# Moving VectorE work of an attention and expert kernel to ScalarE and GpSimd, with deviations by aggregation set singly between long instructions

### What is the reference?

```python
q, k, v = proj(Wq), proj(Wk), proj(Wv)              # x (64, 256, 4) -> (256, 256)
ew, ek = exp(w_bias * mask), exp(k)
y = sigmoid(q) * (ew @ (ek * v)) / (ew @ ek)
h = layernorm(y @ out_w + out_b + flatten(x)) * ln_g + ln_b
h = concat([h, txt])                                # 384 tokens x 256
Q, K, V = layernorm(h) @ Wq.T + bq, ... + bk, ... + bv      # 16 heads of 16
C_Q, C_K = max(|Q|^2 + |L|^2 - 2 Q.L, 0), ...       # L: 64 landmark indices into K
Phi_Q, Phi_K = exp(-C_Q / 16), exp(-C_K / 16)
Y = solve(W_kernel, Phi_K^T @ [V, 1])
h = h + (Phi_Q @ Y_V / max(Phi_Q @ Y_1, 1e-10)) @ Wo.T + bo
h = h + mole(relu(mole(layernorm(h), W1, ...)), W2, ...)   # 256 -> 1024 -> 256, three experts
```

### What was edited?

VectorE gives three things away in the systems phase: `low_x` goes to GpSimd, a turn earlier than its use (so every later step has one more turn of skew); taking V out of PSUM goes to ScalarE as a plain copy, and V's bias is added to the right sides instead (`bvz`, part 2 of `right_sides`); and the waits of `low` no longer include the rounded squares. ScalarE gives the rounded copy of the squares to GpSimd, where it is an addition of zero ahead of the subtraction. The inverse deviations are made with `bn_aggr` and a shorter seed, in rows + 12 steps, and these steps are placed one at a time between longer instructions. In the second phase the woven solver steps move: before, one after each of the eight `hid` evictions and one per deviation step; now eleven after `hid[7]`, five after `low_xt`, and one in every fourth deviation step. Banks of the ring are given per job, and the bias addition in the second phase waits for the norm of two samples before. Core of the diff:

```diff
-        weights_loads += [(a[name][:, :], ins[name].broadcast_to([P, M])) for name in ("ln_g", "ln_b", "bv")]
+        weights_loads += [(a[name][:, :], ins[name].broadcast_to([P, M])) for name in ("ln_g", "ln_b")]
+        weights_loads += [(a["bvz"][h % hpc * slots:(h % hpc + 1) * slots, h // hpc, 0:DA],
+                           ins["bv"][:, h * DA:(h + 1) * DA].broadcast_to([slots, DA])) for h in range(HA)]
...
+            ve.tensor_scalar(a["bvz"][:, :, 0:DA], a["bvz"][:, :, 0:DA], t.reg[:, 1:2], None, ALU.mult)
...
-RSQRT_STEPS = 18
 RSQRT_SEED = 0x5F3759DF
 
 
-def inverse_deviation(ve, x, ST, RS, made, part, between=None):
...
-    if part == 0:
-        follow().tensor_tensor(total, ST[:, :, 1], ST[:, :, 4], ALU.add).then_inc(made.sem, 1)
-        follow(0).tensor_tensor(gap, ST[:, :, 1], ST[:, :, 4], ALU.subtract).then_inc(made.sem, 1)
-        follow(0).tensor_tensor(v, ST[:, :, 2], ST[:, :, 5], ALU.add).then_inc(made.sem, 1)
-        follow(2).scalar_tensor_tensor(out=gap, in0=gap, scalar=0.25, in1=gap, op0=ALU.mult, op1=ALU.mult)\
+def rsqrt_steps(rows):
+
+    return rows + 12
+
+
+def inverse_deviation(ve, x, ST, RS, made, n):
+
+
+
+
+    rows = ST.shape[1]
+    y, neg, v, w = (RS[:, i, :] for i in range(4))
+    MV = RS[:, 4:6, :].rearrange("p a r -> p r a")
+    if n < rows:
+        ve.bn_aggr(MV[:, n, :], ST[:, n, :]).then_inc(made.sem, 1)
+        return
+    ve.wait_ge(made.sem, made.upto(x, n - 1))
+    if n == rows:
+        ve.tensor_scalar(v, MV[:, :, 1], EPS, None, ALU.add).then_inc(made.sem, 1)
+    elif n == rows + 1:
+        ve.tensor_scalar(y.bitcast(I32), v.bitcast(I32), -0.5, float(RSQRT_SEED), ALU.mult, ALU.add)\
             .then_inc(made.sem, 1)
-        follow(2).tensor_scalar(v, v, 1.0 / M, EPS, ALU.mult, ALU.add).then_inc(made.sem, 1)
-        follow().tensor_tensor(v, v, gap, ALU.add).then_inc(made.sem, 1)
-        follow().tensor_scalar(w.bitcast(I32), v.bitcast(I32), 1, None, ALU.logical_shift_right)\
+    elif n == rows + 11:
+        ve.scalar_tensor_tensor(out=neg, in0=MV[:, :, 0], scalar=-1.0, in1=y, op0=ALU.mult, op1=ALU.mult)\
             .then_inc(made.sem, 1)
-        follow().tensor_scalar(y.bitcast(I32), w.bitcast(I32), -1, RSQRT_SEED, ALU.mult, ALU.add)\
-            .then_inc(made.sem, 1)
-    for _ in range((0, 2, 1)[part]):
-        follow().tensor_tensor(w, y, y, ALU.mult).then_inc(made.sem, 1)
-        follow().scalar_tensor_tensor(out=w, in0=w, scalar=-0.5, in1=v, op0=ALU.mult, op1=ALU.mult)\
-            .then_inc(made.sem, 1)
-        follow().scalar_tensor_tensor(out=y, in0=w, scalar=1.5, in1=y, op0=ALU.add, op1=ALU.mult)\
-            .then_inc(made.sem, 1)
-    if part == 2:
-        follow().scalar_tensor_tensor(out=neg, in0=total, scalar=-0.5, in1=y, op0=ALU.mult, op1=ALU.mult)\
-            .then_inc(made.sem, 1)
+    elif (n - rows - 2) % 3 == 0:
+        ve.tensor_tensor(w, y, y, ALU.mult).then_inc(made.sem, 1)
+    elif (n - rows - 2) % 3 == 1:
+        ve.scalar_tensor_tensor(out=w, in0=w, scalar=-0.5, in1=v, op0=ALU.mult, op1=ALU.mult).then_inc(made.sem, 1)
+    else:
+        ve.scalar_tensor_tensor(out=y, in0=w, scalar=1.5, in1=y, op0=ALU.add, op1=ALU.mult).then_inc(made.sem, 1)
...
-        order = ([("kv", 0, 1), ("kv", 1, 1), ("q", 0, 1), ("den", 0, 1), ("num", 0, 1)]
-                 + [("cq", i, 4) for i in range(CH)] + [("t", i, 4) for i in range(NT * TB)]
-                 + [("xt", 0, 3), ("xt", 1, 3)] + [("z", i, 4) for i in range(ZB)]
-                 + [("ak", 0, 3), ("ak", 1, 3), ("aq", 0, 3), ("aq", 1, 3), ("h", 0, 1)]
-                 + [("v", i, 3) for i in range(NT)] + [("ck", i, 3) for i in range(CH)])
+        order = ([("kv", 0, 2), ("kv", 1, 2), ("q", 0, 2), ("den", 0, 2), ("num", 0, 2)]
+                 + [("cq", i, 5) for i in range(CH)] + [("t", i, 5) for i in range(NT * TB)]
+                 + [("xt", 0, 4), ("xt", 1, 4)] + [("z", i, 5) for i in range(ZB)]
+                 + [("ak", 0, 4), ("ak", 1, 4), ("aq", 0, 4), ("aq", 1, 4), ("h", 0, 2)]
+                 + [("v", i, 4) for i in range(NT)] + [("ck", i, 4) for i in range(CH)])
         per = {stage: sum(1 for job in order if job[0] == stage) for stage, _, _ in order}
         ready = {s: Signal(sem("ready_" + s), n) for s, n in per.items()}
         free = {s: Signal(sem("free_" + s), n) for s, n in per.items()}
         h0_made = free["h"] = Signal(sem("h0_made"), 2)
-        ring = Ring(order, free, t.banks, own={"den": (5,), "num": (6,), "h": (7,)}, shared=range(5))
+        own = {"den": (5,), "num": (6,), "h": (7,)}
+        if solver:
+            own |= {"kv": (0, 1), "q": (2,), "cq": (3, 4), "t": (0, 1, 2), "xt": (3, 4), "z": (5,),
+                    "ak": (1, 2), "aq": (3, 4), "v": (0, 1, 2), "ck": (3, 4)}
+        ring = Ring(order, free, t.banks, own=own, shared=range(5))
...
-                act.activation(XO[0:C, x.par, :, :], X[0:C, x.par, :, :].rearrange("p l h -> p h l"), ACT.Copy)\
-                    .then_inc(xo_made.sem, 1)
+                act.wait_ge(xs_high.sem, xs_high.upto(x))
+                act.activation(XO[0:C, x.par, :, :], XS[0:C, x.par, :, :], ACT.Copy).then_inc(xo_made.sem, 1)
...
-                        act.activation(whole[:, i, :], src, ACT.Square, bias=bias[:, i:i + 1])
-                        act.activation(square[:, 0, i, :], src, ACT.Square, bias=bias[:, i:i + 1])\
-                            .then_inc(square_high[stage].sem, 1)
-                return step
+                        act.activation(whole[:, i, :], src, ACT.Square, bias=bias[:, i:i + 1])\
+                            .then_inc(squared[stage].sem, 1)
+                return step
+
+            def take_v(x):
+                for i in range(NT):
+                    act.wait_ge(ready["v"].sem, ready["v"].upto(x, i))
+                    if x.follows(2):
+                        act.wait_ge(ready["z"].sem, ready["z"].upto(x, back=2))
+                    act.activation(VA[:, x.par, i, :, 0:DA], ring.bank("v", i)[:, 0:M].rearrange("p (h d) -> p h d", h=HA),
+                                   ACT.Copy).then_inc(free["v"].sem, 1)
...
-                pipeline(act, [(1, exp_k), (1, exp_q), (3, norm2), (4, kernels_k), (0, split_x), (2, norm1),
-                               (3, take_xt), (4, kernels_q), (3, take("ak")), (3, take("aq")), (0, high_weights)],
-                         peel=6)
+                pipeline(act, [(2, exp_k), (2, exp_q), (5, kernels_k), (4, norm2), (3, norm1), (4, take_xt),
+                               (5, kernels_q), (4, take("ak")), (4, take("aq")), (0, split_x), (4, take_v), (0, high_weights)],
+                         peel=8)
...
-                        po.wait_ge(square_high[stage].sem, square_high[stage].upto(x, i))
+                        po.wait_ge(squared[stage].sem, squared[stage].upto(x, i))
                         if x.follows(1):
                             po.wait_ge(ready[used].sem, ready[used].upto(x, back=1))
+                        po.tensor_tensor(square[:, 0, i, :], whole[:, i, :],
+                                         a["zero"][:, :].broadcast_to([P, whole.shape[2]]), ALU.add)\
+                            .then_inc(square_high[stage].sem, 1)
+                        po.wait_ge(square_high[stage].sem, square_high[stage].upto(x, i))
                         po.tensor_tensor(square[:, 1, i, :], whole[:, i, :], square[:, 0, i, :], ALU.subtract)\
                             .then_inc(square_low[stage].sem, 1)
...
+            def low_x(x):
+                po.wait_ge(xs_high.sem, xs_high.upto(x))
+                if x.follows(3):
+                    po.wait_ge(h_made.sem, h_made.upto(x, back=3))
+                if x.follows(4):
+                    po.wait_ge(square_low["aq"].sem, square_low["aq"].upto(x, back=4))
+                po.tensor_tensor(XS[C:P, x.par, :, :], X[C:P, x.par, :, :].rearrange("p l h -> p h l"),
+                                 XS[C:P, x.par, :, :], ALU.subtract).then_inc(xs_low.sem, 1)
+                po.wait_ge(xs_low.sem, xs_low.upto(x))
...
-            stages = [(2, affine), (4, system), (3, low_square("ak")), (3, landmarks), (3, low_square("aq"))]
-            pipeline(po, stages + ([(0, low_weights)] if solver else []), peel=6)
+            stages = [(1, low_x), (3, affine), (5, system), (4, low_square("ak")), (4, landmarks), (4, low_square("aq"))]
+            pipeline(po, stages + ([(0, low_weights)] if solver else []), peel=8)
...
-            def stats(part):
-                def step(x):
-                    if part == 0:
+            def stats(x):
+                if not (isinstance(x.s, int) and x.s == N):
+                    ve.wait_ge(ready["h"].sem, ready["h"].upto(x))
+                    for i in range(2):
+                        ve.bn_stats(ST[:, i, :], ring.bank("h")[:, i * M:(i + 1) * M]).then_inc(stat1.sem, 1)
+
+            def deviation(n):
+                def step(x):
+                    if n == 0:
```

(160 more changed lines are left out.)

117 lines of the change are left out of this document (41 added, 76 removed).

### What did one profiled run look like?

How to read it: one execution, slowest core, us unless ns; L and a number is a source line. 1 busy time by engine, 2 the same in 40 slices (tenths; PEclk the granted TensorE clock), 3 DMA queues, 4 the chain that set the end, 5 groups by cost and what they waited for, 6 DMA issues and landing times. The chain is left out here.

```text
span 1849.6 us, 34895 instructions
## 1 busy us (share of the span) xinstructions
PE 1670.2 (90%) x11116; PEld 1611.8 (87%) x11116; DVE 1402.6 (76%) x4553; ACT 831.7 (45%) x1584; POOL 429.4 (23%) x534
## 2 busy tenths in 40 slices
PE   1799999999999999898599898999999999999997
PEld 1698888988888888897499898989999999999997
DVE  2778888888888888886577778786867767777773
ACT  3566666766667665664132222223233333333332
POOL 2433444333443334433100101010101001101100
PEclk9899999999999999999699999999999999999999
DMA  4212122212122211210100101010101101111110
GB/s 120 86 53 59 53 61 64 70 55 56 50 70 64 55 55 49 64 51 28 62 27 27 62 27 52 26 55 26 52 29 52 52 26 52 52 35 43 52 35 20
DMA packets 73292, 93.77 MB, mean 51 GB/s; under 512 B 31823, under 2 KB 51345, under 8 KB 73201
## 3 DMA queue, kind: packets, MB, share of 16 engines
q1 hardware_dynamic: 71616, 91.05, 16.4%
q10 hardware_dynamic: 1584, 1.77, 0.3%
HBM read 53.41 MB, written 39.39 MB: 50 GB/s over the span
## 5 line engine op out<-in xcount | busy, mean ns | idle before, releaser
L409 PE MATMUL bank<-w,b_hid 128*128 128x284 f32 x2304 | 353.8, 309 | 37.5 <-DVE b_hid L1681 36.6
L409 PEld LDWEIGHTS bank<-w,b_hid 128*128 128x128 f32 x2304 | 327.3, 198 | 48.5 <-DVE b_hid L1681 46.0
L409 PE MATMUL bank<-b_xt,w 128*128 128x384 f32 x1536 | 317.8, 342 | 0.0
L409 PEld LDWEIGHTS bank<-b_xt,w 128*128 128x128 f32 x1536 | 268.3, 189 | 0.0
L1604 ACT ACTIVATE b_hid<-bank 128x384 fp32r<-128x384 f32 x256 | 126.0, 492 | 259.9 <-PE bank L1539 259.9
L1638 POOL TENSOR_TENSOR b_yy<-b_yl,bz 128x272 f32<-128x272 f32 x32 | 23.4, 731 | 746.7 <-DMA b_yl<-y_spill 746.7
L1681 DVE SCALAR_TENSOR_TENSOR b_hid<-bank,b_hid 128x384 fp32r<-128x384 f32 x256 | 137.0, 552 | 17.0 <-ACT b_hid L1604 16.3
L879 POOL TENSOR_TENSOR a_h<-a_h,a_ln_g 128x256 f32<-128x256 f32 x64 | 45.4, 731 | 362.4 <-ACT a_h L797 362.4
L660 PE MATMUL bank<-a_ew,a_ek 128*128 128x256 f32 x512 | 119.5, 387 | 4.1 <-ACT a_ek L783 4.0
L905 POOL TENSOR_TENSOR a_ks<-a_kw,a_ks 128x400 fp32r<-128x400 f32 x64 | 102.9, 1609 | 81.5 <-ACT a_ks L832 81.5
L1059 DVE TENSOR_SCALAR a_ck<-bank,a_ln 128x384 f32<-128x384 f32 (+1 forms) x128 | 80.2, 626 | 54.7 <-PE bank L730 50.9
(11 more groups left out here) (221 smaller groups left out, 4064.5 us busy)
## 6 DMA issues: line engine op xcount, KB each, us to landing
a_x<-in_x SPq DMA_DIRECT2D x64, 256.0 KB, 4.5
h_spill<-a_h SPq DMA_DIRECT2D x32, 384.0 KB, 2.4
pq_spill<-a_pq SPq DMA_DIRECT2D x32, 384.0 KB, 2.6
b_pq<-pq_spill SPq DMA_DIRECT2D x32, 384.0 KB, 3.4
b_h<-h_spill SPq DMA_DIRECT2D x32, 384.0 KB, 3.8
out<-b_out SPq DMA_DIRECT2D x32, 384.0 KB, 2.5
a_h<-in_txt SPq DMA_DIRECT2D x32, 128.0 KB, 2.0
a_pk<-in_w SPq DMA_DIRECT2D x1, 568.0 KB, 3.6
```

The source lines that it names most:

```text
L409: mm = pe.matmul(out, a, b, start=start and n == 0, stop=stop and n == len(passes) - 1)
```

### What were the times without the change?

| what | value |
|---|---|
| time, median of 3 (lowest to highest) | 1847.57 us (1843.33 to 1848.13) |
| time of the profiled execution | 1851.28 us |
| its span | 1849.6 us |
| granted TensorE clock, mean | 0.969 |
| PE (TensorE matmul) busy | 1670.2 us, 90% |
| DVE (VectorE) busy | 1402.6 us, 76% |
| ACT (ScalarE) busy | 831.7 us, 45% |
| POOL (GpSimd) busy | 429.4 us, 23% |
| PE idle before the second expert product, most of it ended by DVE `b_hid` (L1681) | 37.5 us |
| POOL busy between 40 and 60 us (six instructions) | 15.56 us |
| PE busy between 880 and 920 us, the change of phase | 18.03 of 40 us |

### What happened to the run time?

The kernel now needs 4.2% less time.

The changed kernel took 1769.54 us (median, 1768.53 to 1771.74), the kernel before 1847.85 us beside it: a ratio of 0.9582, 95% interval 0.9563 to 0.9601. The profiled execution of the changed kernel has a span of 1768.5 us at a mean granted clock of 0.989, where the one before had 1849.6 us at 0.969.

What follows compares the result with a forecast made beforehand. TensorE was taken to bound both phases, busy 90% of the span and losing time inside a turn mostly to VectorE. The sum was 1847 - 15 (systems phase) - 35 (second phase) + 10 (start) = 1807 us, between 1760 and 1860.

Steps and rivals of the forecast that it cites:

- all three terms of its sum: Whole kernel: systems phase 15 us less, second phase 35 us less, start 10 us more.
- the woven solver at 58 us: Second phase: woven solver costs TensorE 29.8 against 26.2 us a turn, about 58 us over 16 turns; 35 expected back.
- that 1.65: Systems phase: four GpSimd passes over the keys' squares, at the mean of 1.06 and 2.25 us, take 6.6 us.
- the forecast's wait: Systems phase: TensorE waits for GpSimd about as long as for VectorE before; gain only 15 us, 0.5 a turn.
- The strongest way to the other side: Systems phase: all GpSimd passes take 2.25 us, TensorE waits 4.4 us a turn, about 1905 us; slower given 0.13.
- The start cost 19 us, not 10: Start: first subtraction stands behind GpSimd's split of the weights, delaying the first projections by about 10 us.

### Why was the prediction right in its direction and missed in its terms?

The forecast was 1807 us within 1760 to 1860, faster with a chance of 0.80. The kernel took 1769.5 us against 1847.9, inside the range, 10 us from its lower end, and faster, but twice as far from the old time as forecast. It had bounded the kernel rightly by TensorE and its waits for VectorE; all three terms of its sum were mis-sized. The two phases gave 23 and 25 us more than forecast, the start took 9 us more, so the errors cancelled only in small part; the range of 100 us held them.

**Main cause: the solver steps left the gaps between the `hid` evictions.** The changed kernel's second phase (first to last attention output) takes 836.2 us where it took 896.1. With only the solver steps put back there, one after each eviction and one ahead of each deviation step, the phase took 904.2 us and the kernel 1842.2 us, so this one part is worth all of the phase's gain. With the same 23 steps a turn behind the last eviction the kernel took 1779.4 us: the place costs, not the number. The forecast reckoned the woven solver at 58 us and expected 35 of them back, on the ground that a thinner weave lasts 22 turns instead of 16 and costs in each of them. That was the step that failed: the phase gave 59.9 us. Off the evictions the steps cost little: TensorE issued 1399 matmuls in 200 us with the solver running and 1422 after it, where the kernel before had 1248 and 1422. VectorE was not short of time but late: with the steps woven in, it was busy 257.6 us of 350 and TensorE waited 24.5 us for it; with them apart it was busy 306.1 us of 350 and TensorE did not wait for its evictions. In one turn of the woven form 7.4 us lie between the starts of the fourth and the eighth eviction, in a turn of the changed kernel at the same time 5.5 us; the products themselves come 1.23 us apart where nothing waits (ScalarE takes them up at 1202.79, 1204.02 and 1205.25 us), which is 4.9 us.

About half of the loss in the woven form is wait (30.6 us between 950 and 1700 us). The rest is slower matmuls, at a granted clock of 0.94 over 350 us there and 1.00 in the changed kernel: the second expert product took 322 ns a matmul instead of 297. Why the clock fell is not shown. Waits alone do not tell it, since the systems phase of the kernel before had 28.6 us of them in 400 at a granted clock of 1.00.

**The systems phase gave 38 us, not 15.** The forecast let the keys' landmark distances wait for GpSimd, at 1.65 us a pass over the squares, about as long as TensorE had waited for VectorE before, and gave the phase 0.5 us a turn. The step that failed is that 1.65, a mean of two unlike passes in the trace of before, 1.06 and 2.25 us. The long one began at 519.92 while VectorE's 64x1024 subtraction, which reads two SBUF operands, ran from 519.27 to 521.32:

```profile
519.27 2.05 DVE L1027 TENSOR_TENSOR a_xs<-a_x,a_xs 64x1024 fp32r<-64x1024 f32 x1
```

All 16 long passes between 300 and 700 us meet this subtraction in the same way, and it is what the change takes off VectorE. In the changed kernel the passes take 0.85 and 1.05 us and GpSimd is done 1.1 us ahead of TensorE. With the subtraction back on VectorE the rounding passes over the keys' squares average 1.68 us instead of 0.85, and TensorE waits for GpSimd 0.65 us a turn: the forecast's wait exists, but not in this kernel. The strongest way to the other side, passes of 2.25 us throughout and 1905 us, rested on the same misreading.

The Trainium skill, in "SBUF — State Buffer", section "SBUF: two separate sides", calls the port pair that VectorE and GpSimd share an exclusive lock, "not a bandwidth split": of a VectorE instruction with two SBUF inputs and a GpSimd instruction that reads SBUF, the one that starts first has the pair for its whole length, and the other waits. The trace agrees: the long pass ended at 522.17, 0.85 us after the subtraction (0.84 to 0.86 us in all 16), and a pass that nothing holds back took 1.06 us, a little more.

What ended TensorE's waits in this phase has more than one part. VectorE's subtraction back alone costs 7.8 us of the phase, the shared banks alone 1.8 us, both together 21.9 of the 38.1 us, with V waiting 42.3 us for the eviction of the right sides; each alone covers for the other. The wait for the turned samples (22.2 us before, 1.2 after) stays away in all of them. In ScalarE's list their copy now stands ahead of the split of x; that this new order ended the wait was not tried alone, and neither was V's way out of PSUM through ScalarE. The new wait for the product of exponentials (25.6 us) takes a part back. It comes with the subtraction on GpSimd: there a step of VectorE's deviation chain that stands ahead of this product takes 2.3 to 2.9 us beside it in every turn looked at, and with the subtraction back on VectorE the wait falls from 23.5 to 1.4 us (120 to 760 us).

**The start cost 19 us, not 10.** The forecast saw the first subtraction behind GpSimd's weight split. It missed that the extra turn of skew also puts ScalarE's first exponentials behind the second group of its weight splits: with the subtraction back on VectorE the first projection starts at 39.8 us, the exponentials still wait until 60.1, and only 2.9 of the 18.7 us return (6.6 with the shared banks beside it). It also missed the sixteen loads of V's bias in place of one, which keep ScalarE busy issuing for 8.62 us instead of 0.45 and put its first work back by 4.2 us; this part was not tried alone.

**The deviation steps set singly did not help in the second phase.** The forecast gave them no term of their own. With them in two blocks again the kernel took 1762.1 us, 7 us less: their chain is over 0.9 us sooner in the mean (5.3 instead of 6.2 us), one of its steps meets GpSimd's bias addition in 19 of 28 turns instead of 27, and TensorE's wait of 10.1 us for the norm behind it is gone. How much of the 7 us is the addition, and how much that the steps no longer stand behind evictions, is not told apart.

### What carries over to other kernels?

Read what a thin helper chain costs from where it stands among the instructions that the bounding engine waits for, and not from the load of its engine: the same 23 steps cost 63 us more in one place than in another, and VectorE was busier where TensorE did not wait. Before a mean duration goes into a sum, look at the single instructions behind it and at what ran beside the long ones, since the change may remove exactly that, or bring a new meeting of the same kind. And when two parts of a change can each end a wait, undoing one shows little; undo both.

### What did the runs show of the hardware?

Several small VectorE instructions with two SBUF operands lasted until the GpSimd instruction that they met was over: a product of 128x5 took 2.85 us beside a GpSimd subtraction of 2.91 us, and one of 128x3 took 1.76 us beside one of 1.84 us, where 0.15 to 0.17 us is usual. Not each overlap does this: an instruction of 128x25 with two SBUF operands that started at 519.20, 0.03 us behind a GpSimd pass of 1.06 us, took 0.17 us. Evictions of 128x400 that read one operand from PSUM met GpSimd passes at 515 us and took no longer than without (two in 1.16 us either way). In the runs here the granted clock of the second phase, while the solver ran, was 0.93 to 0.95 (windows of 200 us from 1000 us on) where TensorE stopped for `b_hid` about once or more in a turn, and 1.00 where it did not.
